# Free banks and tiles at both ends of the last stage, and two blocks of programs joined into one

**Trace summary.** How to read it: one execution, slowest core, us unless ns; L and a number is a source line. 1 busy time by engine, 2 the same in 40 slices (tenths; PEclk the granted TensorE clock), 3 DMA queues, 4 the chain that set the end, 5 groups by cost and what they waited for, 6 DMA issues and landing times. The chain is left out here.

```text
span 1749.5 us, 57635 instructions
## 1 busy us (share of the span) xinstructions
PE 1632.0 (93%) x23618; PEld 1262.4 (72%) x23618; DVE 1198.4 (68%) x2016; ACT 1253.0 (72%) x2345; POOL 110.5 (6%) x189
## 2 busy tenths in 40 slices
PE   6999999999999999999999876568999999999995
PEld 6999999999999999999999622144444444444442
DVE  5777777777777777777777555963666666666664
ACT  5888888888888888888888644803566566566662
POOL 3000000010000000000000000000000000000000
PEclk9999999999999999999999899656999999999998
DMA  5565565666665665665666498900233333333334
GB/s 147 161 172 163 161 172 163 165 172 175 164 169 163 170 169 157 173 168 158 170 180 164 138 386 343 404 5 14 60 80 79 80 79 80 79 80 79 79 80 88
DMA packets 97153, 257.73 MB, mean 147 GB/s; under 512 B 23048, under 2 KB 29084, under 8 KB 96924
## 3 DMA queue, kind: packets, MB, share of 16 engines
q1 hardware_dynamic: 85496, 219.86, 42.4%
q0 software_dynamic: 10880, 35.40, 9.9%
q10 hardware_dynamic: 644, 0.49, 0.2%
HBM read 127.03 MB, written 85.08 MB: 121 GB/s over the span
## 5 line engine op out<-in xcount | busy, mean ns | idle before, releaser
L288 PE MATMUL gates<-state,w_high 64*128 64x384 f32 x4608 | 505.8, 338 | 0.0
L288 PEld LDWEIGHTS gates<-state,w_high 64*128 64x128 f32 x4608 | 418.0, 185 | 0.0
L1230 PE MATMUL psd<-shared 32*32 32x384 f32 x10368 | 298.7, 497 | 0.9 <-ACT shared L1399 0.6
L288 PE MATMUL gates<-state,w_low 64*128 64x384 f32 x2304 | 268.2, 338 | 0.0
L1230 PEld LDWEIGHTS psd<-shared 32*32 32x32 f32 x10368 | 165.0, 103 | 134.0 <-issue 79.8
L288 PE MATMUL gates<-x_both,w_high 64*128 64x384 f32 x2304 | 237.4, 338 | 13.9 <-ACT w_high L342 13.9
L347 ACT ACTIVATE sig_f<-gates 48x384 f32<-48x384 f32 x384 | 187.0, 487 | 44.3 <-PE gates L288 39.7
L288 PEld LDWEIGHTS gates<-x_both,w_high 64*128 64x128 f32 x2304 | 207.6, 186 | 13.9 <-ACT w_high L342 13.9
L288 PEld LDWEIGHTS gates<-state,w_low 64*128 64x128 f32 x2304 | 209.2, 185 | 0.0
L1459 DVE SCALAR_TENSOR_TENSOR acc<-shared,acc 128x768 f32<-128x768 f32 x144 | 146.5, 1018 | 86.6 <-ACT acc L1369 82.8
L1459 DVE SCALAR_TENSOR_TENSOR acc<-h,shared,acc 128x768 f32<-128x768 f32 x144 | 146.5, 1018 | 79.9 <-ACT acc L1369 76.0
(11 more groups left out here) (148 smaller groups left out, 1634.2 us busy)
## 6 DMA issues: line engine op xcount, KB each, us to landing
x_taps<-x_both SPq DMA_DIRECT2D x192, 195.5 KB, 3.3
x_raw<-x_steps SPq DMA_DIRECT2D x192, 192.0 KB, 3.2
h_rows<-h_new SPq DMA_DIRECT2D x168, 192.0 KB, 2.7
h_in<-h_rows SPq DMA_DIRECT2D x42, 768.0 KB, 5.8
x_last<-x_both SPq DMA_DIRECT2D x192, 98.0 KB, 3.0
shared<-x_parts SPq DMA_DIRECT2D x24, 768.0 KB, 9.4
out<-y SPq DMA_DIRECT2D x48, 336.0 KB, 5.5
out<-z POOLq DMA_DIRECT2D x48, 336.0 KB, 5.7
```

The costliest lines, as they stand in the source:

```text
L288: return nc.tensor.matmul(gates[p][d][:, m, 0:NH], w[own, n, m, :], moving[own], start=start, stop=stop)
L1230: mm = nc.tensor.matmul(psd[lane:lane + 32, 2 * x + i, 0:NH], wt[own, to:to + 32], h1p[2 * (s % 2) + x][own, dy + 4 * m:dy + 4 * m + 4, dx ...
```

**Old kernel.**

| what | us |
|---|---|
| median of three runs | 1757.93 |
| profiled execution | 1751.33 |
| its span | 1749.5 |
| TensorE, busy | 1632.0 (93%) |
| VectorE, busy | 1198.4 (68%) |
| ScalarE, busy | 1253.0 (72%) |
| copy `out<-y`, 336 KB, median from issue to landing | 5.5 |
| add `out<-z`, 336 KB, median from issue to landing | 5.7 |
| mean granted TensorE clock | 0.963 of full speed |

**Computes.**

```python
hs_f = convlstm_scan(x rows, w_f, b_f)                    # 96 steps down the rows, batch 8, 48 channels, width 96
hs_b = convlstm_scan(x rows, w_b, b_b, reverse=True)
y = einsum('oc,bchw->bohw', w_proj, concat(hs_f, hs_b))
x = relu(gamma * (y - mean(y)) * rsqrt(var(y) + eps) + beta) + x        # statistics over batch, rows, columns

mask = (conv1x1(x, w_mask) + b_mask >= 0)                 # one value for each pixel
s = sigmoid(mean(x, (2, 3)) @ w_sal.T + b_sal)            # 288 hidden channels for each image
vector = (s >= the 144th largest of its image)
h = relu(bn1(conv1x1(x, w_pw1))) * maxpool3x3(mask) * vector
h = relu(bn_d(depthwise3x3(h, w_dw))) * mask * vector
out = x + bn2(conv1x1(h, w_pw2)) * mask
```

**Patch.** Residual and selection become one block. The sums are signalled to TensorE by `sums_ready`; of the last three logits blocks the pairs 0 and 1 are computed ahead of selection's first matmuls and the pairs 2 and 3 after its first three spreading matmuls; the comparison of the logits stands after `chosen`. In bottleneck the first three `pw1` jobs get banks of their own (`ps1`, then the halves of `psd`), and in chunk 0 the job `SECOND_PAIR, 1` follows the first three taps. In the last chunk group 1's `pw2` stands ahead of the last four taps, the last group is summed in `ps1`, the group before it is masked into `acc[0]` (`z_late`) and added with a semaphore of its own, and `relu2` goes ahead of `relu2p`. The diff, cut:

```diff
         ps_z = ctx.enter_context(nc.psum_tensor("ps_z", [P, C], F32))
         ps_t = ctx.enter_context(nc.psum_tensor("ps_t", [P, B], F32))
+        ps = ps_t[:, 0:2]
+        sums_ready = sem("sums_ready")
...
+            dve.wait_ge(added, PARTS)
+            nc.vector.tensor_reduce(sums[:], part_sums[:].rearrange("p (n b) -> p b n", b=HB), AX.X, ALU.add).then_inc(sums_ready, 1)
...
             marks["chosen"] = d[0]
+            dve.wait_ge(limit_ready, 1)
+            dve.wait_ge(logits_done, 1)
+            nc.vector.tensor_scalar(masks, logits[:], limit[:, 1:2], None, ALU.is_ge).then_inc(masks_ready, 1)
             dve.wait_ge(pe_did, marks_pe("places", 0))
...
         def _(act):
+            act.wait_ge(step, 6)
+            nc.scalar.activation(root[:], tmp[:], ACT.Sqrt).then_inc(rooted, 1)
+            act.wait_ge(step, 13)
+            for i in range(PARTS):
+                at = own(i)
+                nc.scalar.activation(at, at, ACT.Relu, bias=folded[:, 1, 7:8],
+                                     scale=folded[:, 0, 7:8]).then_inc(relued, 1)
+
             act.wait_ge(pe_did, 1)
             for g in range(NG):
...
+            pe.wait_ge(pairing_loaded, 16)
+            pe.wait_ge(step, 3)
+            nc.tensor.matmul(ps, pairing[:], moments[:], start=True, stop=True).then_inc(averaged, 1)
+            pe.wait_ge(mask_loaded, 48)
+
+            def block_of(j, pairs):
+                for pair in pairs:
+                    for half in range(2):
+                        lanes = slice(64 * half, 64 * half + 64)
+                        mm = nc.tensor.matmul(logits[32 * pair:32 * pair + 32, half, :], w_one[lanes, 31 - j:63 - j],
+                                              y[lanes, pair].rearrange("p r w -> p (r w)")[:, BLOCK * j:BLOCK * (j + 1)],
+                                              start=(j == 0), stop=(j == BLOCKS - 1), skip_group_check=True)
+                if j == BLOCKS - 1 and pairs[-1] == HB - 1:
+                    mm.then_inc(logits_done, 1)
+
+            for j in range(BLOCKS - 3):
+                if j % 3 == 0:
+                    pe.wait_ge(added, HB * (j // 3 + 1))
+                block_of(j, range(HB))
+            pe.wait_ge(added, PARTS - 2)
+            for j in range(BLOCKS - 3, BLOCKS):
+                block_of(j, (0, 1))
+
             def did(mm, name):
                 mm.then_inc(pe_did, 1)
                 t[0] += 1
                 assert t[0] == marks_pe(*name), name
 
             pe.wait_ge(loaded, 80)
+            pe.wait_ge(sums_ready, 1)
...
                     pe.wait_ge(dve_did, marks["counted", b - 2])
                 did(nc.tensor.matmul(ps_b[b % 2][0:HG, 0:HID], ones[0:HG, 0:HG], spread[b % 2][:], start=True, stop=True),
                     ("spread", b))
+                if b < 3:
+                    block_of(BLOCKS - 3 + b, (2, 3))
...
+
         z = sb("z", [P, CPX])
+        z_late = acc[0]
...
+        LATE = group(NCH - 1, NZ - 2)
+        LAST = group(NCH - 1, NZ - 1)
+
+
+
+        def bank_of(j, n):
+            return (ps1[:, n], psd[:, n], psd[:, 2 + n])[j if j < 3 else 0]
+
+        def sums_of(n):
+            return ps1 if n == LAST else ps2
...
 
                 def begin(j, bank):
 
-                    at_least(pe, relu1_done, 2 * (J + j) + bank)
+                    if j not in (1, 2):
+                        at_least(pe, relu1_done, 2 * (J + j) + bank)
...
                     if these[0] == 0:
 
-                        pe.wait_ge(relu1_done, 2 * (J + job(c, k, 1)) + 3)
+
+                        pe.wait_ge(relu1_done, 2 * (J + (job(c, k, 1) if s else job_b(0))) + 3)
...
 
-                    pe.wait_ge(zm_done, Z + n + 1)
+                    if n == LAST:
+                        pe.wait_ge(relu1_done, 2 * (J + ALL_JOBS) + 1)
+                    else:
+                        pe.wait_ge(zm_done, Z + n + 1)
+                    to_sums = sums_of(n)
...
                     pw1(c, SECOND_PAIR, 0)
                     if c:
                         pw2(c - 1, 1)
-                    pw1(c, SECOND_PAIR, 1)
+                    if c:
+                        pw1(c, SECOND_PAIR, 1)
                     taps(c, 0, (0, 1, 2))
                     if c:
                         pw2(c - 1, 2)
+                    else:
+                        pw1(c, SECOND_PAIR, 1)
                     taps(c, 0, (3, 4, 5))
                     pw1(c, DVE_PAIR, 0)
                     taps(c, 0, (6, 7, 8))
@@ -1297,8 +1314,10 @@
                     taps(c, 2, (0, 1, 2, 3, 4))
                     if c + 1 < NCH:
                         pw1_b(c + 1)
+                    else:
+                        pw2(c, 1)
                     taps(c, 2, (5, 6, 7, 8))
-                for g in (1, 2, 3):
+                for g in (2, 3):
                     pw2(NCH - 1, g)
...
+                relu2(NCH - 1, 2)
                 relu2p(NCH - 1, 2, 0)
                 relu2p(NCH - 1, 2, 1)
-                relu2(NCH - 1, 2)
...
                     dve.wait_ge(pw2_done, Z + n + 2)
                     dve.wait_ge(mask_in, 32 * (Z + n + 1))
-                    at_least(dve, out_added, 16 * (Z + n))
-                    zm, m = (v[:].rearrange("p (m n) -> p m n", m=2) for v in (z, mask))
-                    nc.vector.scalar_tensor_tensor(zm, ps2[:, :, 0:NH], wt[:, W_ZT:W_ZT + 1], m, ALU.add,
+                    if n != LATE:
+                        at_least(dve, out_added, 16 * ((ALL_Z - 1) * o + n - (n == LAST)))
+                    zm, m = (v[:].rearrange("p (m n) -> p m n", m=2) for v in (z_late if n == LATE else z, mask))
+                    nc.vector.scalar_tensor_tensor(zm, sums_of(n)[:, :, 0:NH], wt[:, W_ZT:W_ZT + 1], m, ALU.add,
                                                    ALU.mult).then_inc(zm_done, 1)
...
+                    late = n == LATE
+                    pool.dma_start(out_lanes[:, at:at + CPX], (z_late if late else z)[0:HI + C],
+                                   accum_op=ALU.add).then_inc(late_added if late else out_added, 16)
+                pool.wait_ge(out_added, 16 * (ALL_Z - 1) * (o + 1))
+                pool.wait_ge(late_added, 16 * (o + 1))
 
             over_passes(pool, one_pass)
```

More of the change, by code:

```diff
@@ L582, in _, with residual @@
             dve.wait_ge(row_measured, H)
-def residual(nc, shared, y, stats, consts, norms, x_parts, x_copied, sums, folded, prefetch, w_mask, b_mask, mask_rows, masks_stored):
+def residual(nc, shared, y, stats, consts, norms, x_parts, x_copied, sums, folded, prefetch, w_mask, b_mask, mask_rows, masks_stored,
+             cst, ws, bs, par, loaded, place, passes):
     PART = X1_PART
@@ L615, in residual @@
         part_sums = sb("part_sums", [P, PARTS])
-        ps = ctx.enter_context(nc.psum_tensor("moment_ps", [P, 2], F32))
         logits = ctx.enter_context(nc.psum_tensor("logits", [P, 2, BLOCK], F32))
@@ L622, in residual @@
         step, averaged, rooted, relued, added = (sem(n) for n in ("step", "averaged", "rooted", "relued", "added"))
+        ident, ones = cst[:, P:2 * P], cst[:, 2 * P:3 * P]
+        before = cst[:, 3 * P:3 * P + HG]
+        sal = sb("sal", [HG, NG, B])
+        spread = [sb(f"spread{n}", [HG, NG, HG]) for n in range(2)]
+        above = sb("above", [HG, NG, B])
+        chosen = sb("chosen", [HG, NG, B])
+        scratch = sb("scratch", [HG, NG, HID])
+        most = sb("most", [HG, 1])
+        scales = sb("scales", [C, C])
+        ps_s = ctx.enter_context(nc.psum_tensor("ps_s", [P, NG, B], F32))
+        ps_b = [ctx.enter_context(nc.psum_tensor(f"ps_b{n}", [P, 512], F32)) for n in range(2)]
+        ps_p = ctx.enter_context(nc.psum_tensor("ps_p", [P, NG, B], F32))
+        ps_z = ctx.enter_context(nc.psum_tensor("ps_z", [P, C], F32))
+        ps_t = ctx.enter_context(nc.psum_tensor("ps_t", [P, B], F32))
+        ps = ps_t[:, 0:2]
+        sums_ready = sem("sums_ready")
+        scales_ready, scales_spread, w2_scaled = (sem(n) for n in ("scales_ready", "scales_spread", "w2_scaled"))
+        dve_did, pe_did, act_did = (sem(n) for n in ("dve_did", "pe_did", "act_did"))
         block = ctx.enter_context(nc.Block())
+        d, t = [0], [0]
+        marks = {}
         def load(sp, i):
@@ L654, in _ @@
                              masks[32 * pair:32 * pair + BLOCKS]).then_inc(masks_stored, 16)
[L656 to L681, removed]
         @block.vector
@@ L699, in _ @@
             dve.wait_ge(nv_loaded, 16)
-            then(nc.vector.tensor_copy(half_stat[:], ps[:]))
+            then(nc.vector.tensor_copy(half_stat[:], ps))
             nc.vector.tensor_copy(nv[:, 3, 7:8], half_stat[:, 0:1]).then_inc(side_step, 1)
@@ L858, in _ @@
             did(mm, ("places", 0))
+        @block.gpsimd
+        def _(pool):
+            nc.gpsimd.memset(w_one[:], 0.0).then_inc(one_clear, 1)
 def marks_pe(what, n):
@@ L1096, in bottleneck @@
         w_in = sem("w_in")
-        out_added = sem("out_added")
+        out_added, late_added = sem("out_added"), sem("late_added")
```

(29 more changed lines are left out.)

**Forecast.** The prediction took bottleneck as a chain of TensorE work, with the three changed stretches ending in waits other than long compute. Its terms, 6.2 + 4 + 5.2 = 15.4 us off 1757.93, gave 1742.5 us, range 1737 to 1749.

**Outcome.** The kernel now needs 1.2% less time.

| | before | after |
|---|---|---|
| median of four runs, us | 1756.86 | 1734.70 |
| range of the runs, us | 1752.4 to 1758.12 | 1732.39 to 1735.56 |
| profiled execution, us | 1751.33 | 1735.14 |
| its span, us | 1749.5 | 1733.1 |
| mean granted TensorE clock | 0.963 | 0.972 |

The ratio is 0.9876, with a 95% interval of 0.9856 to 0.9897: 22 us less. The prediction was 15.4 us less, and its range ended at 1737. The profiled execution of before (1751.33 us) is shorter than all four timed runs of it, so the two spans differ by only 16.4 us.

The account below looks back on a forecast made before the run.

Parts of the forecast that it names:

- the term for the front: Front of bottleneck: three of TensorE's waits for ScalarE go, 2.9 us, and one moved job costs less; 4 us.
- three waits of about 1 us each: Front of bottleneck: banks of their own remove three of TensorE's 0.84 to 1.20 us waits, 2.9 us together; one stays.
- 1.1 us for one job at a higher clock: Front of bottleneck: the job behind the taps costs about 1.1 us less than the 2.70 us of its like.
- The join: Residual and selection as one block: selection's first matmuls start about when sums and constants are there, gap 7.96 us; 6.2 us.
- The 1.8 us that the prediction gave back: At the join: allowance for constants that land late and moved logits matmuls squeezed into a loop with little TensorE room.
- The last groups: End of bottleneck: a second tile lets the group before the last be masked near 1727.3, last add near 1735; 5.2 us.
- The floor: Last groups: the new floor is the last group's copy of y, some 5.5 us, not the mask.
- the 5.5 that were counted: Last groups: the last group's copy of y, asked for near 1729.2, takes some 5.5 us.
- A shift that passes through: Bottleneck stage: it is a chain of TensorE work, so a gain at its front should pass through to the end.
- The strongest way to no gain: Shorter bursts at lower clock, logits stalling selection's loop, copy and add sharing bandwidth eat 15 us: 1759 us; within 0.5% 0.08.
- The three terms: Join 6.2 us, front of bottleneck 4 us, last groups 5.2 us: 15.4 us in sum.

**Why the prediction was wrong: the front's waits also held the clock.**

The direction and all three places were right: the change brings its time at the join of residual and selection, at the front of bottleneck and in the last groups. The forecast was 15.4 us, the measurement 22 us (ratio 0.9876, 0.9856 to 0.9897). The main cause of the difference is the term for the front: it was put at 4 us and measured 8.8 us, because the matmuls there also ran at a higher clock. The numbers below are from eight traces: before, after, the three parts of the change each alone, the front's two halves each alone, and the kernel before with its gaps filled.

**The front of bottleneck (forecast 4 us; wrong in size).** The front runs from the first `pw1` matmul to the first one of the sixth job, the DVE pair's. In three traces without any change there it took 22.72 to 22.79 us, in two with it 14.11 and 13.77: 8.8 us. The prediction counted three waits of about 1 us each as gone, and 1.1 us for one job at a higher clock. The waits were right: TensorE's idle time in the front fell from 3.94 to 0.97 us. The step that failed is the price of the work: all matmuls but that one job were left at the durations of the rows of before. Their busy time fell from 18.84 to 13.14 us for the same work, 5.7 us where 1.1 were counted, at a mean granted clock of 0.63 before and 0.86 after. The second job went from 2.70 to 1.84 us, the third from 3.11 to 2.08, the fifth from 2.70 to 1.07, and the 192 taps from 7.27 to 5.54.

Before, with a wait ahead of each of the jobs two to five, the clock was at its lower level (0.50 of full speed, 1.2 GHz) in most of the first 18 us; after, only the first 4 us were at 0.50 and the next 4 us at 0.99, almost all at the upper level (2.4 GHz). Three kinds of experiment bear on it. With the front's change alone the stretch took 13.77 us instead of 22.78. With four matmuls whose sums nobody reads put into the gaps, no bank and no order changed, it took 18.84 us and reached full clock after 8 us, with more work in it: in that trace it was the gaps, not the banks as such, that held the clock. With the new banks alone, and so two waits of 0.97 and 0.93 us left, the clock rose early but fell to 0.71 for a while, and the stretch took 17.19 us; with the fifth job moved behind the first taps and nothing else (a single run) it took 19.97 us. Both halves of the front's change are needed for its whole gain. The Trainium skill, page "TensorE: Matmul & The Clock Gate", section "A second HAM failure mode: psum-queue depth-cycling", describes a kernel whose TensorE "micro-idles between MM groups frequently enough that HAM oscillates" between the two clocks (HAM is the page's name for what sets the clock). This case's traces agree: 0.50, then 0.93, then 0.50 again behind waits of 0.84 to 1.20 us.

**The join (forecast 6.2 us; right, slightly short).** In six traces without the join the time from the sums to bottleneck's first matmul was 55.87 to 59.27 us (mean 57.7), in two with it 50.32 and 51.15: 7.0 us. The joined block alone gave a ratio of 0.9956 (0.9942 to 0.9970), 7.7 us. The 1.8 us that the prediction gave back for late constants and moved logits were too many. The constants do land late, but cost only 0.47 us. The moved logits matmuls cost 0.8 us between the two profiled runs: from the first spreading matmul to the first matmul behind the spreading loop it is 16.43 us after and 15.60 before. Selection's first matmuls make that good, with 1.18 us where they took 2.05 before, so that from there to bottleneck it is 49.85 us after and 49.82 before. A higher clock in the loop itself gave nothing: where no logits stand between them, the pairs of matmuls of 288 columns start every 1.85 us, whether a pair takes 0.73 us (after) or 1.27 (before), as each waits for VectorE's next tile `spread`.

**The last groups (forecast 5.2 us; right in the mean of two traces).** From the mask multiplication of the last group of chunk 10, the last chunk but one, to the end it is 43.0 to 46.1 us in six traces without the change (mean 44.1), and with it 39.14 in the kernel after and 37.56 with the end's change alone: 5.7 us in the mean, but only 3.9 us between the profiled runs of before and after. The floor was named rightly: the last add waits for the last group's copy of `y`, asked for only after the group before it is masked. Its sizes were not all right. The prediction had the last add 11.3 us after the mask multiplication of the last chunk's group 1; it went out after 13.3 us with the whole change and 11.1 us with the end's change alone (16.5 before). The last copy took 6.52 us in the first and 4.56 us in the second, instead of the 5.5 that were counted. An add of the same size was issued 0.6 us before it in the first and 2.0 us after it in the second; whether that or chance makes the difference stays open. And group 1's mask multiplication comes 0.5 to 1.0 us sooner after group 0's, as its sums stand ahead of the last taps, which was not counted.

**A shift that passes through.** That the middle of the stage is a chain of TensorE work held: between the front and the end it took 487.5 to 490.1 us in all eight traces, whatever the front had done.

**The strongest way to no gain** that the prediction named was a pattern of shorter bursts at a lower clock, moved logits that stall selection's loop, and a copy that shares the queues with an add. At the front the opposite of the first happened: the change made the bursts longer and the clock higher. The second cost 0.8 us, and the third can be the 1 us by which the last copy was longer than counted, which no run tells from chance.

The three terms as traced, 7.0 + 8.8 + 5.7 = 21.5 us, are close to the 22.2 us between the medians, while the prediction had 15.4. One thing stays open. By their times, the three parts alone are 7.7, 14 and 8.6 us less, 30 in all, where the whole gives 22; the front alone (14 us, 10 to 17) stands out most against its trace (9 us). And filled gaps shortened the front by 4 us in the trace and not the whole time (ratio 0.9995, 0.9981 to 1.0010). The unchanged 1140 us ahead of the join differ by 4.7 us between the eight traces (1138.3 to 1143.0), as much as each of these two disagreements; no run shows what moves them, or whether that is the reason.

**What to carry to other kernels.**

Price a stretch of matmuls at the clock that it will have after the change, not the one in its rows: where TensorE starts after a pause, take idle and busy time of the stretch apart, look at the granted clock in short windows, and ask whether the change closes the gaps that keep it low. Here the removal of 3 us of waits came with another 5.7 us of shorter matmuls. PSUM banks that only later work needs are a cheap way to let the first jobs run unbroken, but the waits after them count too: with one of them closed as well, by moving a job, the front fell from 17.19 to about 14 us. And give an end that is a chain of small transfers one more tile, then look which transfer is the next floor.

**What the runs showed of the hardware.**

Gaps as short as 0.84 to 1.20 us, one ahead of each of four successive jobs of 1.55 to 3.11 us, came with a granted clock of 0.50 in most of the first 18 us of the stage in three traces out of three (before, the joined block alone, the end alone). Within that the clock varied: 0.76 and 0.67 in the third and fourth 4 us of the kernel before, 0.50 in both with the joined block alone, and the front took 22.7 to 22.8 us in all three. Once the clock was up, it fell to 0.71 over 4 us behind two gaps of 0.97 and 0.93 us with the new banks alone. Yet one gap of 0.97 us in the kernel after, and one of 0.92 us in the kernel with filled gaps, left it at 0.99 to 1.00, and the wait of 0.96 us that ScalarE causes some 28 us (before) or 20 us (after) into the stage was followed by a clock of 0.80 and 0.77 over 4 us each in the kernel before, and by 1.00 in the kernel after. So the length of a gap alone does not say what the clock will do.

A job of four matmuls of 480 columns took 2.70 us at the lower level and 1.07 to 1.08 us at the upper one.

Copies of 336 KB to `out` took 5.5 us in the median of the kernel before. The last one took 6.52 us in the kernel after, where an add of the same size was issued 0.6 us before it, and 4.56 us with the end's change alone, where the add came 2.0 us after it.
